# The order of gather, scatter and sum in the last stretch of an audio tower

### What does this kernel compute?

```python
def _L1_ffn_ref(x, switch_w, switch_b, expert_w, expert_b):
    xf = x.reshape(N, D)                       # 8 batches of 746 rows, D = 128
    probs = softmax(xf @ switch_w.T + switch_b)
    route_probs, routes = max(probs), argmax(probs)   # one of 16 experts a row
    oh = one_hot(routes, E)
    pos = take_along_axis(cumsum(oh, axis=0), routes[:, None], axis=1)[:, 0] - 1
    keep = pos < capacity
    buf = zeros((E, capacity, D)).at[routes, pos].set(xf)
    y = einsum('ecd,efd->ecf', buf, expert_w) + expert_b[:, None, :]
    gathered = y[routes, minimum(pos, capacity - 1)]
    return where(keep[:, None], gathered, xf) * route_probs[:, None]
h = h + _L1_ffn_ref(_layernorm(h), ...)
```

### What was edited?

The gather of a batch moves on GpSimd from the head of a step to its end, behind both halves of the scatter of the batch two behind it. The sum and the store of the result ("mix") move to the next step, on VectorE behind the projection, on SyncE behind the first store of the experts. The pipeline becomes one step longer.

```diff
 END = {
-    "gather": (0, 0, 0, 0.5, 0),
-    "mix": (0, 0, 20.5, 0, 24),
+    "gather": (0, 0, 0, 17, 0),
+}
+
+LATE = {
+    "mix": (0, 0, 12, 0, 13),
 }
@@ def third_plan(engine, i):
-    for kind, items, b in (("end", END, i - 3), ("route", ROUTE, i - 1), ("fuse", FUSE, i), ("gates", GATES, i + 1)):
+    for kind, items, b in (("end", LATE, i - 4), ("end", END, i - 3), ("route", ROUTE, i - 1), ("fuse", FUSE, i), ("gates", GATES, i + 1)):
@@ def third_part(engine, run):
-    for i in range(1 if engine in DRAIN else 0, B + 3):
+    for i in range(1 if engine in DRAIN else 0, B + 4):
         run(third_plan(engine, i))
```

### What did one profiled run look like?

How to read it: one execution, slowest core, us unless ns; L and a number is a source line. 1 busy time by engine, 2 the same in 40 slices (tenths; PEclk the granted TensorE clock), 3 DMA queues, 4 the chain that set the end, 5 groups by cost and what they waited for, 6 DMA issues and landing times. The chain is left out here.

```text
span 2112.3 us, 44248 instructions
## 1 busy us (share of the span) xinstructions
PE 1613.9 (76%) x10741; PEld 838.2 (40%) x10741; DVE 1729.3 (82%) x3290; ACT 1603.0 (76%) x3135; POOL 1007.7 (48%) x1973
## 2 busy tenths in 40 slices
PE   5688888866778878788787887878878788766653
PEld 5677777754322222222222222222222222345542
DVE  4346666646999999999999999999999999776650
ACT  2244444444899999999999999999999999844431
POOL 1233333332245555555555555555555555546443
PEclk7799999988799999999999999999999999977776
DMA  3666666564101111111111111111101110035554
GB/s 90 186 173 196 199 196 195 175 205 148 58 29 31 29 29 30 32 30 29 29 30 31 31 29 29 30 32 30 29 29 30 31 31 29 12 112 140 160 163 124
DMA packets 216434, 170.02 MB, mean 80 GB/s; under 512 B 33547, under 2 KB 197491, under 8 KB 216371
## 3 DMA queue, kind: packets, MB, share of 16 engines
q1 hardware_dynamic: 205459, 141.69, 23.4%
q0 software_dynamic: 7168, 12.24, 2.1%
q10 hardware_dynamic: 3744, 15.34, 1.9%
HBM read 117.95 MB, written 51.19 MB: 80 GB/s over the span
## 5 line engine op out<-in xcount | busy, mean ns | idle before, releaser
L1932 DVE TENSOR_REDUCE stat<-ps 128x1 f32<-128x746 f32 x768 | 720.6, 938 | 1.8 <-PE ps L1033 1.7
L1046 PE MATMUL ps<-parts 99*128 99x373 bf16 x1476 | 370.5, 333 | 134.6 <-ACT x_t L1362 58.6
L1033 PE MATMUL ps<-parts 96*128 96x373 bf16 x1476 | 368.9, 332 | 111.9 <-ACT x L1353 56.3
L1066 PE MATMUL ps<-x_t,v_head 128*17 128x373 f32 (+1 forms) x1536 | 312.9, 486 | 0.0
L1362 ACT ACTIVATE x_t<-ps 128x746 f32<-128x746 f32 x384 | 306.9, 799 | 2.5 <-PE ps L1046 1.6
L1033 PEld LDWEIGHTS ps<-parts 96*128 96x128 bf16 x1476 | 101.9, 109 | 428.7 <-ACT xin L1353 113.2
L1046 PEld LDWEIGHTS ps<-parts 99*128 99x128 bf16 x1476 | 102.3, 108 | 366.3 <-ACT x_t L1362 156.7
L1645 POOL CAST mp<-stat 128x6 bf16<-128x6 f32 x128 | 24.0, 188 | 454.6 <-DVE stat L1932 454.6
L1938 DVE TENSOR_REDUCE stat<-xin 128x1 f32<-128x746 f32 x192 | 179.2, 933 | 0.0
L1938 DVE TENSOR_REDUCE stat<-x_t 128x1 f32<-128x746 f32 x192 | 179.2, 933 | 0.0
L1672 POOL TENSOR_TENSOR stat<-stat,plus_half 128x6 f32<-128x6 f32 x128 | 170.7, 1334 | 14.8 <-POOL mp L1655 6.9
(11 more groups left out here) (305 smaller groups left out, 3307.8 us busy)
## 6 DMA issues: line engine op xcount, KB each, us to landing
arena<-in_L_ffn_w SPq DMA_DIRECT2D x176, 256.0 KB, 3.5
parts<-parts_dram SPq DMA_DIRECT2D x246, 72.0 KB
parts_dram<-parts ACTq DMA_DIRECT2D x26, 576.0 KB, 3.8
parts<-parts_dram SPq DMA_DIRECT2D x246, 48.0 KB
ys_dram<-v_all SPq DMA_DIRECT2D x40, 256.0 KB, 2.6
max_dram<-mp_t SPq DMA_DIRECT2D x512, 1.1 KB
v_all<-xs_dram SPq DMA_DIRECT2D x8, 832.0 KB, 6.7
parts<-parts_dram SPq DMA_DIRECT2D x246, 24.0 KB
```

What stands on the lines that cost most here:

```text
L1033: last = nc.tensor.matmul(ps[0:m, 2 * (t % 2) + r, 0:W], q_of(g, slot)[0:SK, c0:c0 + m], k_of(g, slot)[0:SK, r * PITCH:r * PITCH + W], sta ...
L1046: last = nc.tensor.matmul(ps[0:m, 4 + r, 0:W], k_of(g, slot)[0:STACK, c0:c0 + m], q_of(g, slot)[0:STACK, r * PITCH:r * PITCH + W], start=T ...
L1066: last = nc.tensor.matmul(ps[c:c + VD, bank, 0:W], v_head[slot // 2][0:m, k, :], e_ring[n_slot(slot, k)][0:m, r, 0:W], start=(kt == 0), st ...
L1932: nc.vector.tensor_reduce(stat[slot][:, 0, t:t + 1], ps[:, 2 * (t % 2):2 * (t % 2) + 2, 0:W], XY_AXES, ALU.max, negate=True).then_inc(s["n ...
```

### What were the times without the change?

| | |
|---|---|
| median of three runs | 2121.01 us (2119.11 to 2122.97) |
| the profiled execution's own time | 2114.15 us |
| its span | 2112.3 us |
| VectorE busy | 1729.3 us (82%) |
| TensorE busy | 1613.9 us (76%) |
| ScalarE busy | 1603.0 us (76%) |
| GpSimd busy | 1007.7 us (48%) |

### What was predicted before the run?

The prediction took GpSimd's gather ahead of the scatter to set the 28.1 us pace, then a one-hot loop. One scatter gaining 7.7 us and five 4.3 each gave 29 us, drain unchanged: 2121 - 29 = 2092 us, range 2083 to 2104.

### Faster or slower?

New time over old: 0.9835, so faster.

The changed kernel took 2086.68 us (median of four runs, 2078.39 to 2094.21) against 2121.45 us of the kernel before in the same session (four runs, 2119.11 to 2122.97): ratio 0.9835, 95% interval 0.9814 to 0.9857, a gain of 34.8 us. The execution that was profiled took 2085.47 us with a span of 2083.7 us, so the two spans differ by 28.6 us. In it the last stretch began 2.8 us later than before (first scatter at 1867.09 instead of 1864.25, behind code that the change doesn't touch), so the stretch itself became 31.4 us shorter.

The account below looks back on a forecast made before the run.

Parts of the forecast that it names:

- The gather before the scatter sets the pace: GpSimd's queue, last stretch: an older batch's gather waits for expert stores, takes 7.7 us, then the scatter starts; 28.1 us a batch.
- The gather goes behind the scatter: GpSimd: the scatter starts at about 1970.2, and the gather runs while TensorE works on the experts; by this alone 21.5 us.
- The scatter would start 6.6 us earlier: GpSimd, last stretch: the scatter starts at about 1970.2 instead of 1976.76, as VectorE had its positions at 1970.07.
- the next one-hot holds the pace at 23.4 us: Next batch's rank matmuls need VectorE's one-hot, finished at 1990.29; from 1966.97 this gives a 23.4 us floor without a gather.
- contention: Gather against row loads in the last stretch: some contention puts the pace at 23.8 us, a gain of 4.3 us a batch.
- The first scatter gains the whole 7.7 us: Six scatters stand behind a gather: the first, with no earlier pace, gains 7.7 us, the other five 4.3 each; 29 us.
- The drain stays as long as it was: End of the kernel: one more gather and sum is left over but fits under the last batch's experts; no added time.
- The way to the other side: Gather delays next batch's row and weight loads by the scatter's gain, extra gather adds 7.7 us: 2129 us; slower 0.04.

### Why the prediction came out right, and where its terms were off

The kernel became 34.8 us faster by the medians (2121.45 to 2086.68 us); the prediction had 29 us and 2092 us, and its range held the time. Of the 34.8 us the two traces hold 28.6; the other 6 us lie in how far each profiled execution was from its median and have no term in the sum. The main cause of the gain is that a loop through the gather was cut. Before, GpSimd waited 10.4 us for the expert rows of the gather's batch to be stored, spent 7.7 us on the gather, and only then issued the next batch's scatter, whose positions had been ready for 6.7 us. The last two of those stores stood on SyncE behind a row load that itself waits for the newest scatter, so scatter, row load, store, gather and scatter formed a circle of 28 us a batch. The chain of waits of the kernel before shows one turn of it (L822 is the row load, L829 the expert store, xin the gather, xs_dram the scatter; start, us, what):

```profile
1956.59 3.17 DMA xs_dram<-h_cur,pos_all
1959.83 0.38 SPq L822
...
1960.93 2.30 SPq L829
1963.33 4.62 DMA ys_dram<-v_all
...
1969.07 1.01 POOL xin L1713
...
1976.76 1.04 POOL xs_dram L1696
```

In the changed kernel the scatter starts 0.3 us after its positions, and a batch takes 24.1 us.

- *The gather before the scatter sets the pace.* Right, and shown from two sides: with one gather of six the kernel before went from 28.4 to 24.8 us a batch (from scatter to scatter, batches 2 to 6) and took 2078.8 us, while the same cut left the changed kernel's pace where it was (24.0 against 23.9 us).
- *The gather goes behind the scatter.* This is only part of how it works. GpSimd alternates scatter and gather in both kernels; in steady flow the change makes the gather take a batch one scatter older, whose stores are long done. That the wait for the stores was the weak link is shown by moving only SyncE's row load behind the last stores: 2099.8 against 2116.8 us, with GpSimd's order as before. The order itself paid in one place, the first scatter of the series behind the window statistics on GpSimd: 8.2 us, and as much when the gather was moved alone.
- *The scatter would start 6.6 us earlier, but the next one-hot holds the pace at 23.4 us, with contention 23.8.* The loop was the right one: the rank matmuls (which turn VectorE's one-hot table of experts into the rows' places) now start 0.1 us after the one-hot is done. Its length was 24.1 us; the floor is 23.3 us by the rows it was read from (1966.97 to 1990.29). Of the 0.8 us between, the gathers' traffic is at most 0.2: with one gather of six the rank matmuls follow each other every 23.9 us. The windows place nearly all of it at the head of the loop: from the rank matmuls to the end of the first experts' matmuls it now takes 5.6 us at a granted clock of 0.56, before 4.9 us at 0.67, while the 18.5 us behind that are as long as they were. The 12 matmuls at the end of this head took 1.47 us before, at a granted clock of 1.00, and 2.11 us now, at 0.66, with no idle time in either. The clock's two levels are 0.5 (1.2 GHz) and 1.00 (2.4 GHz). Before, it was at 0.50 while TensorE stood idle for the rows (1959.00 to 1964.19) and was back at 1.00 by 1970.37; in the changed kernel TensorE's wait for the rows is shorter (1.7 us up to 1955.03), the clock was still 1.00 up to 1955.00, and it stood at 0.50 from 1957.00 to 1961.86. So the prediction had nothing for the term that made up most of the difference, the clock, and 0.4 us for contention. No run isolates why the clock rises later in the loop. The windows (us, busy times and counts of PE, PEld, DVE, ACT, POOL, then granted clock, DMA share, GB/s), first before, then after:

```profile
1966.97:1971.84 4.87, 4.87 (x37) 4.50 (x36) 3.91 (x17) 0.60 (x1) 2.15 (x3) 0.67 0.43 120
1971.84:1990.29 18.45, 11.83 (x76) 8.12 (x73) 14.29 (x60) 10.37 (x22) 11.47 (x12) 0.92 0.44 127
```

```profile
1958.33:1963.97 5.64, 5.64 (x36) 4.93 (x37) 4.71 (x20) 0.14 (x1) 1.98 (x2) 0.56 0.38 114
1963.97:1982.46 18.49, 13.57 (x83) 9.25 (x81) 13.41 (x56) 11.23 (x24) 13.00 (x13) 0.94 0.73 203
```

- *The first scatter gains the whole 7.7 us, the other five 4.3 us each: 29 us.* Measured 8.2 us and 5.3, 4.4, 4.7, 3.5 and 4.5 us, a mean of 4.5: 30.5 us. The term was too small by 5%.
- *The drain stays as long as it was, because the extra gather and sum fit under the last batch's experts.* Nearly: 27.5 instead of 28.5 us from the last scatter to the last gather, and the fit is tight. Before, the last expert store stood on SyncE behind the result's stores, which waited for a gather and its sum. In the changed kernel gather, sum, gather, sum and gather follow each other on GpSimd and VectorE, because the one gather buffer is free only when the sum of the batch before is done, and the last gather waits for the last sum. The experts would have allowed it hardly sooner: the last expert store, issued at 2064.7, landed 1.7 us later, and with one gather of six, where the last gather waits for that store, it began at 2067.32 instead of 2067.26. That both ends fall together is luck; the prediction gave the gathers' series no length. The timeline of GpSimd in the changed kernel:

```profile
2054.53 0.96 POOL L1716 DMA_INDIRECT xin<-ys_dram,pos_all  x1 [6.07 <-DVE h_all L2062]
...
2067.26 0.96 POOL L1716 DMA_INDIRECT xin<-ys_dram,pos_all  x1 [5.40 <-DVE h_all L2062]
```

- *The way to the other side, that the gather's traffic delays the loads by as much as the scatter gained and the extra gather lengthens the drain.* Neither happened. The gather does compete: over the same five batches one issue takes 1106 ns on average instead of 976, but GpSimd then still waits 5 us for positions, so this costs nothing.

What the prediction left out is that the sum's later place is a condition of the gain. With the gather moved alone, the sum in its old place held VectorE 12.3 us and SyncE's row load behind it, a batch took 33.5 us, and the kernel took 2146.4 us, 30 us more than the kernel before in the same session (2116.8).

### What carries over to other kernels?

In a pipeline of in-order queues, follow the wait in a circle: an engine that is 48% busy can set the pace when its head-of-queue item waits for a transfer that stands, on another queue, behind something waiting for this engine's last output. Give such an item a batch one step older, and move what consumes it by the same step, or the wait only changes its engine. Then look for the next loop in the trace of before: the floor that one finds there (23.3 us here, 24.1 measured) says how much of the freed time (6.6 us) will be kept (4.5 us).

### What did the runs show of the hardware?

SyncE took longer to issue an expert store right behind the row loads than ahead of them. Behind the two loads (832 and 512 KB) the chain of waits of the kernel before has 2.2 to 2.5 us for the issue of the first store (256 KB):

```profile
1931.85 2.45 SPq L829
...
1960.93 2.30 SPq L829
...
2017.75 2.47 SPq L829
```

With the row loads put behind the last two stores, the issue of every store from 1980 to 2000, the two in front of the row loads among them, took 0.36 to 0.44 us. No run shows what makes the difference.

A gather took longer to land while other transfers moved. From the start of the last issue to the landing the chain of the changed kernel has 5.04 us for the sixth batch's gather, 4.44 us for the seventh's and 2.63 us for the last, which had the transfers to itself:

```profile
2047.46 5.04 DMA xin<-ys_dram,pos_all
...
2060.86 4.44 DMA xin<-ys_dram,pos_all
...
2073.59 2.63 DMA xin<-ys_dram,pos_all
```

The Trainium skill's page "DMA: Bandwidth & Descriptors" (section "Queues, rings and completion order") says that each DMA engine goes round between the queues that have work for it, a packet at a time. The three landings agree with such sharing, but no run here separates it from other causes.
